# Query and key stripes filled by transfers within SBUF, with a new table of step offsets

### Which function is being tuned?

```python
def _L1_attn_ref(q, W_query, W_key, W_val, W_out):   # q: [16, 512, 128]
    norm = 1.0 / np.sqrt(KEY_DIM)                    # 16 heads, KEY_DIM 8
    Q = jnp.einsum('bsd,hdk->hbsk', q, W_query)
    K = jnp.einsum('bsd,hdk->hbsk', q, W_key)
    V = jnp.einsum('bsd,hdv->hbsv', q, W_val)
    scores = norm * jnp.einsum('hbqk,hbnk->hbqn', Q, K)
    attn = jax.nn.softmax(scores, axis=-1)
    heads = jnp.einsum('hbqn,hbnv->hbqv', attn, V)
    return jnp.einsum('hbqv,hve->bqe', heads, W_out)

xn = _layernorm(x, axis=-1)
x = x + _L0_attn_ref(xn, ...) * _silu(_L0_ffn_ref(xn, ...))   # recurrence; 2 of 8 experts
xn = _layernorm(x, axis=-1)
x = x + _L1_attn_ref(xn, ...) * _silu(_L1_ffn_ref(xn, ...))   # attention; 2 of 8 experts and a shared one
```

### What was edited?

The weights of queries and keys are first put into another order of columns (`aqk_sb`), so that the two groups of four heads that make one half stand interleaved in 16 partitions to a stripe. The stripes hold two groups (a duo) each instead of one. A stack step is now one for each half of the heads, on SyncE's queue: 24 transfers that move 16 partitions of 512 tokens each from `qk_hi` or `qk_lo` to 8 partitions of 2 x 512. The rows of ones in `ks` are set once at the start. The selection matrix, its load, its products and the copies out of the bank are gone. A product of scores takes 24 rows (26 for "soft") instead of 32. One ScalarE step of the first layer (the tanh of "finish") waits for a decay step more, and the table of single offsets is replaced for all engines, with `STACK_BEFORE` 14.0 instead of 7.92.

```diff
+Q_PARTS, K_PARTS = (0, 1, 0), (0, 0, 1)
+KROWS = DK * len(Q_PARTS)
-STACK_BEFORE = 7.92
+STACK_BEFORE = 14.0
 NUDGE = {
...
-        d[1, "stack", AQ, g] = max(start + every * fills_each * g - STACK_BEFORE, d[1, "qk", AK] + 0.1)
-        d[1, "stack", AK, g] = max(start + every * fills_each * g - STACK_BEFORE / 2, d[1, "qk", AK] + 0.2)
+        if g % 2 == 0:
+            d[1, "stack", g // 2] = max(start + every * fills_each * g - STACK_BEFORE, d[1, "qk", AK] + 2.0)
...
-        qs = sb("qs", [P, RING, T], F32R)
-        ks = sb("ks", [P, RING, T], F32R)
+        qs = sb("qs", [P, RING, 2, T], F32R)
+        ks = sb("ks", [P, RING, 2, T], F32R)
...
+        STACKED = 16 * 2 * HG * len(Q_PARTS)
...
+            def stack(s):                                  # SyncE
+                n, _, _, half = s
+                now = 2 * n + half
+                if now >= RING:
+                    n_old, half_old = divmod(now - RING, 2)
+                    old = (n_old, 1, "soft", 2 * half_old + 1, NT - 1, 0)
+                    b = fills(old)[0]
+                    sp.wait_ge(filled[b], fill(old, b))
+                for k, (dst, parts) in enumerate(((qs, Q_PARTS), (ks, K_PARTS))):
+                    sp.wait_ge(emptied[MISC[1]], fill((n, 1, "qk", AQ + k), MISC[1]))
+                    for j in range(HG):
+                        rows = slice(32 * j + 16 * half, 32 * j + 16 * half + 16)
+                        for i, part in enumerate(parts):
+                            first = 32 * j + DK * i
+                            sp.dma_start(dst[first:first + DK, now % RING].bitcast(F32),
+                                         (qk_hi, qk_lo)[part][rows, k, :].bitcast(F32)).then_inc(stacked[now % RING], 16)
...
                 elif kind == "qk":                          # TensorE
-                    mm(room(s, misc)[:], sq[:, which[0], :], xnT1[:], start=True, stop=True).then_inc(filled[misc], 1)
-                elif kind == "stack":
-                    k, g = which[0] - AQ, which[1]
-                    pe.wait_ge(emptied[MISC[1]], fill((n, 1, "qk", which[0]), MISC[1]))
...
-                    mm(ps[:], select_sb[:, 2 * k, g, :], qk_hi[:, k, :], start=True, stop=False)
-                    mm(ps[:], select_sb[:, 2 * k + 1, g, :], qk_lo[:, k, :], start=False, stop=True).then_inc(filled[misc], 1)
+                    mm(room(s, misc)[:], aqk_sb[:, which[0] - AQ, :], xnT1[:], start=True, stop=True).then_inc(filled[misc], 1)
                 elif kind == "smax":
...
-                    if (q, pair) == (0, 0):
-                        pe.wait_ge(emptied[MISC[1]], fill((n, 1, "stack", AK, g), MISC[1]))
+                    now = (NG * n + g) // 2
+                    if (q, pair) == (0, 0) and g % 2 == 0:
+                        pe.wait_ge(stacked[now % RING], STACKED * (now // RING + 1))
...
-                    if (k, pair) == (0, 1):                 # soft
+                    if pair == 1 and k < 2:
                         pe.wait_ge(mrow_in, 32 * (NG * n + g + 1))
...
+                    act.wait_ge(expd_done, 13 * n + LEVEL["cross128"])   # ScalarE, finish of layer 0
                     act.wait_ge(comb_math[0], 3 * (n + 1))
...
                 elif kind == "qk":                          # ScalarE
-                    A(qk_hi[:, k, :], content(s, misc)[:], ACT.Copy, scale=QSCALE[k]).then_inc(qkhi_done, 1)
-                elif kind == "stack":
-                    slot = (NG * n + which[1]) % RING
-                    free_slot(n, which[1])
-                    if which[0] == AQ:
-                        A(qs[:, slot, :], content(s, misc)[:], ACT.Copy).then_inc(emptied[misc], 1)
-                    else:
-                        A(ks[:, slot, :], content(s, misc)[:], ACT.Identity, bias=cols_sb[:, COL_KONE:COL_KONE + 1]).then_inc(emptied[misc], 1)
+                    ps = content(s, misc)
+                    if n > 0:
+                        for old in (2 * n - 2, 2 * n - 1):
+                            act.wait_ge(stacked[old % RING], STACKED * (old // RING + 1))
+                    A(qk_hi[:, k, :], ps[:], ACT.Copy, scale=QSCALE[k]).then_inc(qkhi_done, 1)
```

More of the change, by code:

```diff
@@ L133 @@
[L133 to L137, removed]
@@ L142 @@
[L142 to L146, removed]
@@ new lines @@
+        (0, 0, 'gate', 6): -4.397, (0, 0, 'gate', 7): 12.24, (0, 0, 'gate', 8): 2.805, (0, 0, 'gate', 9): 5.184, (0, 0, 'gate', 10): 4.484,
+        (0, 0, 'gate', 11): 2.656, (0, 0, 'level', 0): 3.675, (0, 0, 'level', 1): 2.593, (0, 0, 'level', 2): 4.555, (0, 0, 'level', 3): 9.416,
+        (0, 0, 'level', 4): 4.702, (0, 0, 'lora', 0): -6.951, (0, 0, 'lora', 1): -10.007, (0, 0, 'lora', 2): -4.764, (0, 0, 'lora', 3): -6.943,
+        (0, 0, 'lora', 4): -8.965, (0, 0, 'mixin'): -6.702, (0, 0, 'normT'): -16.527, (0, 0, 'pair'): -0.878, (0, 0, 'proj', 0): -9.64,
@@ new lines @@
+        (1, 0, 'level', 2): 7.048, (1, 0, 'level', 3): 9.74, (1, 0, 'level', 4): 6.902, (1, 0, 'lora', 0): -8.461, (1, 0, 'lora', 1): -2.245,
+        (1, 0, 'lora', 2): -0.487, (1, 0, 'lora', 3): -6.797, (1, 0, 'lora', 4): 4.076, (1, 0, 'mixin'): -16.129, (1, 0, 'normT'): -21.559,
+        (1, 0, 'pair'): 5.067, (1, 0, 'proj', 0): 1.146, (1, 0, 'proj', 1): -7.342, (1, 0, 'proj', 3): 5.75, (1, 0, 'route'): -22.137,
+        (1, 0, 'value'): 4.213, (1, 0, 'wkv'): -4.662, (1, 0, 'wkvT'): 1.484, (1, 0, 'wkvsum'): -3.729, (1, 1, 'attnv'): -7.739,
@@ new lines @@
+        (2, 0, 'level', 2): -4.384, (2, 0, 'level', 3): 1.462, (2, 0, 'level', 4): -1.717, (2, 0, 'lora', 0): 5.749, (2, 0, 'lora', 1): 5.151,
+        (2, 0, 'lora', 2): 1.569, (2, 0, 'lora', 3): -0.248, (2, 0, 'lora', 4): -0.977, (2, 0, 'mixin'): 0.063, (2, 0, 'normT'): -1.812,
+        (2, 0, 'pair'): 0.587, (2, 0, 'proj', 0): -0.926, (2, 0, 'proj', 1): 1.595, (2, 0, 'proj', 3): -0.938, (2, 0, 'rank'): 2.691,
[5 rows of a table added]
+        (2, 1, 'down', 2): 4.706, (2, 1, 'down', 3): 3.452, (2, 1, 'down', 4): -0.369, (2, 1, 'down', 5): 0.023, (2, 1, 'down', 6): 0.229,
@@ new lines @@
+        (2, 1, 'soft', 3, 2, 1): -2.734, (2, 1, 'soft', 3, 3, 0): 0.134, (2, 1, 'soft', 3, 3, 1): -1.837, (2, 1, 'up', 0): 4.429,
[5 rows of a table added]
+        (3, 0, 'finish'): -2.382, (3, 0, 'level', 0): 3.396, (3, 0, 'level', 1): 4.949, (3, 0, 'level', 2): 1.444, (3, 0, 'level', 3): 1.736,
+        (3, 0, 'level', 4): 0.837, (3, 0, 'lora', 0): 0.571, (3, 0, 'lora', 1): -0.54, (3, 0, 'lora', 2): 0.157, (3, 0, 'lora', 3): 0.111,
+        (3, 0, 'lora', 4): 0.914, (3, 0, 'mixin'): 0.769, (3, 0, 'normT'): 1.144, (3, 0, 'pair'): 0.124, (3, 0, 'proj', 0): -1.707,
@@ new lines @@
+        (4, 0, 'gate', 7): 2.666, (4, 0, 'gate', 8): -0.609, (4, 0, 'gate', 9): -1.56, (4, 0, 'gate', 10): -0.018, (4, 0, 'gate', 11): 2.201,
+        (4, 0, 'level', 0): 1.008, (4, 0, 'level', 1): -0.885, (4, 0, 'level', 2): -1.331, (4, 0, 'level', 3): 2.111, (4, 0, 'level', 4): 3.551,
+        (4, 0, 'lora', 0): 4.994, (4, 0, 'lora', 1): 4.157, (4, 0, 'lora', 2): -1.072, (4, 0, 'lora', 3): 1.309, (4, 0, 'lora', 4): -1.315,
+        (4, 0, 'mixin'): -2.081, (4, 0, 'normT'): -3.336, (4, 0, 'pair'): 1.077, (4, 0, 'proj', 0): -5.305, (4, 0, 'proj', 1): 0.685,
@@ new lines @@
+        (5, 0, 'level', 2): 1.613, (5, 0, 'level', 3): -0.238, (5, 0, 'level', 4): 2.537, (5, 0, 'lora', 0): 5.999, (5, 0, 'lora', 1): 4.685,
+        (5, 0, 'lora', 2): 5.502, (5, 0, 'lora', 3): 5.886, (5, 0, 'lora', 4): 1.042, (5, 0, 'mixin'): 2.435, (5, 0, 'normT'): -0.232,
+        (5, 0, 'pair'): 0.351, (5, 0, 'proj', 0): 3.677, (5, 0, 'proj', 1): 5.73, (5, 0, 'proj', 3): 0.225, (5, 0, 'route'): 1.491,
+        (5, 0, 'value'): -1.444, (5, 0, 'wkv'): -2.869, (5, 0, 'wkvT'): -6.191, (5, 0, 'wkvsum'): 0.444, (5, 1, 'attnv'): 2.97,
@@ L1004 @@
     },
     "sp": {
-        (0, 0, 'fetch', 0): np.float64(2.539), (0, 0, 'fetch', 1): np.float64(5.561), (0, 0, 'fetch', 2): np.float64(-1.9),
-        (0, 0, 'fetch', 3): np.float64(-18.963), (0, 0, 'fetch', 4): np.float64(-38.235), (0, 0, 'fetch', 5): np.float64(-14.922),
-        (0, 0, 'keep'): np.float64(-4.355), (0, 0, 'weights', 0): np.float64(-17.136), (0, 0, 'weights', 1): np.float64(-16.946),
-        (0, 0, 'weights', 10): np.float64(2.497), (0, 0, 'weights', 11): np.float64(-3.246), (0, 0, 'weights', 12): np.float64(-6.775),
@@ L1035 @@
-        (2, 0, 'fetch', 4): np.float64(9.855), (2, 0, 'fetch', 5): np.float64(-35.892), (2, 0, 'keep'): np.float64(9.992),
-        (2, 0, 'load'): np.float64(-18.338), (2, 0, 'weights', 0): np.float64(-6.76), (2, 0, 'weights', 1): np.float64(6.236),
-        (2, 0, 'weights', 10): np.float64(3.559), (2, 0, 'weights', 11): np.float64(0.703), (2, 0, 'weights', 12): np.float64(-1.616),
-        (2, 0, 'weights', 13): np.float64(-4.724), (2, 0, 'weights', 14): np.float64(-3.052), (2, 0, 'weights', 15): np.float64(-0.496),
@@ L1084 @@
-        (4, 1, 'weights', 6): np.float64(-3.335), (4, 1, 'weights', 7): np.float64(-1.003), (4, 1, 'weights', 8): np.float64(-10.699),
```

(125 more changed lines are left out.)

1410 lines of the change are left out of this document (473 added, 937 removed), and 61 rows, old and new, of the table NUDGE.

### What does the profiler show before the change?

How to read it: one execution, slowest core, us unless ns; L and a number is a source line. 1 busy time by engine, 2 the same in 40 slices (tenths; PEclk the granted TensorE clock), 3 DMA queues, 4 the chain that set the end, 5 groups by cost and what they waited for, 6 DMA issues and landing times. The chain is left out here.

```text
span 2438.9 us, 48854 instructions
## 1 busy us (share of the span) xinstructions
PE 2118.0 (87%) x16602; PEld 1357.5 (56%) x16602; DVE 1544.5 (63%) x3351; ACT 1154.7 (47%) x1877; POOL 1242.1 (51%) x1364
## 2 busy tenths in 40 slices
PE   2576899999899999998899989999899989898884
PEld 1463456566565655666565655656565656554452
DVE  2226576686758576776668586776768486665551
ACT  0122345555455545555455545554455545454442
POOL 3144617455753756555753756564753747434503
PEclk5776699999999999999999999998999899998797
DMA  3330132433333342534334332433333333331241
GB/s 113 114 94 14 50 93 94 132 102 117 117 110 109 108 117 89 146 97 120 111 113 117 104 114 88 138 100 115 109 113 112 98 118 93 114 90 39 61 137 53
DMA packets 308754, 248.16 MB, mean 102 GB/s; under 512 B 31040, under 2 KB 300064, under 8 KB 308512
## 3 DMA queue, kind: packets, MB, share of 16 engines
q1 hardware_dynamic: 292128, 211.46, 29.2%
q0 software_dynamic: 16384, 33.59, 4.7%
HBM read 195.77 MB, written 48.10 MB: 100 GB/s over the span
## 5 line engine op out<-in xcount | busy, mean ns | idle before, releaser
L2411 DVE TENSOR_REDUCE rowmax<-bank_s 128x2 f32<-128x1024 f32 x508 | 619.4, 1219 | 214.5 <-PE bank_s L1858 212.8
L2028 ACT ACTIVATE probs<-bank_st 128x1024 f32<-128x1024 f32 x508 | 518.9, 1022 | 303.5 <-PE bank_st L1876 300.3
L1698 PE MATMUL bank_x<-xT_sb,wbuf 128*128 128x128 f32 x2944 | 437.3, 292 | 58.2 <-DVE hid L2293 34.0
L1698 PEld LDWEIGHTS bank_x<-xT_sb,wbuf 128*128 128x128 f32 x2944 | 378.3, 198 | 175.0 <-DVE hid L2293 83.4
L2172 POOL DMA_INDIRECT yg<-ys_d,index x256 | 250.7, 979 | 273.4 <-issue 198.1
L1858 PE MATMUL bank_s<-ks,qs 32*128 32x512 f32 x1016 | 264.5, 516 | 21.9 <-DVE rowmax L2411 20.3
L2293 DVE SCALAR_TENSOR_TENSOR hid<-hid,bank_x 128x512 f32<-128x512 f32 x224 | 148.7, 664 | 204.2 <-ACT hid L1958 201.7
L1876 PE MATMUL bank_st<-qs,ks 32*128 32x512 f32 x1016 | 265.2, 517 | 10.9 <-ACT probs L2028 10.3
L1890 PE MATMUL bank_pv<-probs,v 128*32 128x512 f32 x2048 | 263.8, 635 | 4.2 <-ACT probs L2028 4.0
L2301 DVE TENSOR_TENSOR hid<-hid,bank_x 128x512 f32<-128x512 f32 x224 | 148.8, 664 | 143.7 <-PE bank_x L1698 118.1
L1716 PE MATMUL bank_x<-wbuf,hid 128*128 128x128 f32 x1472 | 218.5, 293 | 13.2 <-DVE hid L2301 13.0
(11 more groups left out here) (237 smaller groups left out, 3464.2 us busy)
## 6 DMA issues: line engine op xcount, KB each, us to landing
wbuf<-up SPq DMA_DIRECT2D x368, 128.0 KB
wbuf<-gate SPq DMA_DIRECT2D x368, 128.0 KB
wbuf<-down SPq DMA_DIRECT2D x368, 128.0 KB
xs_sb<-xs_d SPq DMA_DIRECT2D x80, 256.0 KB
ys_d<-y_sb SPq DMA_DIRECT2D x80, 256.0 KB, 3.0
xn<-x SPq DMA_DIRECT2D x16, 256.0 KB, 3.8
x<-x SPq DMA_DIRECT2D x16, 256.0 KB, 3.5
yg<-ys_d,index POOLq DMA_INDIRECT x256
```

Source lines behind the costliest of these rows:

```text
L1698: last = mm(ps[:, (FT * i + f) * P:(FT * i + f + 1) * P], wbuf[:, load % WRING, part, f * P:(f + 1) * P], rows, start=True, stop=True)
L2028: A(probs[:, pair_slot(n, g, k, pair)].rearrange("p i c -> p (i c)"), content(s, b)[:], ACT.Exp).then_inc(emptied[b], 1)
L2411: v.reduce_max(peaks[:, PAIR * pair:PAIR * pair + PAIR, q], ps, AX).then_inc(emptied[b], 1)
```

### What were the times without the change?

| | |
|---|---|
| time, median of 3 runs | 2451.52 us (2449.38 to 2457.73) |
| span of the profiled execution, first to last instruction | 2438.9 us; its own time was not kept apart from the three runs |
| granted TensorE clock, mean over the span | 0.922 |
| busy over the span: TensorE, VectorE, ScalarE, GpSimd | 2118.0, 1544.5, 1154.7, 1242.1 us |
| SyncE's queue, waits for TensorE before weight loads (L1601) | 714.1 us in 146 waits, longest 15.1 |
| SyncE's queue, waits for the row maximum (L1564) | 279.8 us in 33 waits, longest 81.6 |

### Faster or slower?

Slower: a run takes 8.4% more time than it did.

| | before | after |
|---|---|---|
| time, median | 2450.62 us (2449.38 to 2457.73, 4 runs) | 2656.77 us (2652.06 to 2657.52, 4 runs) |
| ratio to before | | 1.0836, 95% interval 1.0811 to 1.0862 |
| span of the profiled execution | 2438.9 us | 2655.5 us |
| mean granted TensorE clock | 0.922 | 0.857 |

What follows compares the result with a forecast made beforehand. The prediction took TensorE, 92% busy between 600 and 2000 us, to bound the kernel. 2451.5 us less 118.8 for the selection products gave 2333; about 30 us of waits and delays made it 2363 us, range 2315 to 2430.

Steps and rivals of the forecast that it cites:

- the 30 us that the forecast set aside for waits and delays: Whole kernel: about 30 us of gain lost to other engines' waits, weights delayed behind bursts and a new order not fitted everywhere.
- the selection products are worth their 118.8 us at the end: TensorE, stripe fills: removing 128 pairs at 0.928 us each saves 118.8 us, mostly off the end.
- SyncE has room: SyncE's queue: it waits over 1000 us in sum, so 768 added transfers, 415 to 460 us in all, fit.
- The length of a burst: SyncE's queue: 24 transfers a stack at 0.54 to 0.60 us each, estimated at 13 to 14.4 us.
- The way to the other side: Bursts delay weights or stripes; TensorE stalls 5 us at 32 stacks, 160 us, ending about 2493 us; slower: chance 0.14.
- The new table of offsets: Order of steps on all engines: not fitted everywhere, one part of the about 30 us of gain expected back as loss.

### Why was the prediction wrong?

The forecast was faster, 2363 us in a range of 2315 to 2430; measured were 2656.77 us, outside the range and on the other side. Of the 294 us between the two, about 134 are a gain that did not come: 119 us were expected from the removed products, and taking them out alone cost some 15 us. Most of the rest is what the bursts of transfers cost beyond the 30 us that the forecast set aside for waits and delays.

**The main cause.** The 768 new transfers are issued by SyncE in bursts of 24, each issue holds its queue 0.67 us, and a burst holds it 17 us. Weight loads and token fetches stand in the same queue in a fixed order and come late; TensorE waits, and after such waits its products run for a time at the lower clock (granted clock 0.51 for 17 us after one wait of 3.2 us). With the transfers left out after the third stack the changed kernel took 2477.8 us, with all of them sent where nobody waits for them 2658.6 us, and with the same bytes there in 6 transfers a stack instead of 24, 2481.7 us. So 170 to 180 us of the 206 come from the bursts' hold on the queue, and neither the bytes nor the wait for the stripes is needed for it. Between the changed kernel without the later transfers and with them TensorE's idle time rises from 328.5 to 438.0 us and its busy time from 2150.7 to 2217.5 us.

**The step that failed first: that the selection products are worth their 118.8 us at the end.** The forecast took 0.928 us a pair from the busy times of two groups, because TensorE was busy 92% of the time. With the products taken out of the kernel before and nothing added, the time was 2456.0 us, 0.6% more (0.2% to 1.0%). The instruction rows of the two profiles show where the gain went:

- Busy times of groups overlap. All groups of TensorE's products in the kernel before add up to 2585.1 us, while it is busy 2118.0: 467.1 us lie over one another. Without the products these are 2511.0 and 2091.5, 419.5 us. So 47.6 of the 113.1 us that the 122 removed pairs had in their groups were, by this account, covered by other products.
- The remaining products' groups grew by 39.0 us. The mean clock gives an estimate to set beside it: with only two levels, full and half, the time at half clock is 2 x (1 - 0.922) x 2438.9 = 380 us before and 2 x (1 - 0.908) x 2453.8 = 452 us without the products, and half of the difference is 36 us.
- Idle time rose from 320.9 to 362.3 us, 41.4 us, with longer waits for the other engines.

In sum -113.1 + 47.6 + 39.0 + 41.4 = +14.9 us, the difference of the two spans. An engine that is 92% busy was here not the only limit: what was taken from it had in part been covered already, and the rest came back as waits on the others and as slower products at a lower mean clock.

**That SyncE has room.** The forecast argued that SyncE waits over 1000 us in sum and named the fixed order only as a risk. SyncE's waits still add up to 1041.9 us in the changed kernel. The sum was no measure: what counted was how long one burst holds up the next weight load. The length of a burst was put at 13 to 14.4 us, from transfers of the kernel before that take 0.54 to 0.60 us; it is 17 us.

**The way to the other side.** It was named rightly, late weights or stripes behind the bursts, but priced at 2493 us with a chance of 0.14. It set 5 us of waiting at each of 32 stacks against a saving of 119 us that doesn't exist, and it left out the clock. The groups of TensorE's products, selection products aside, add up to 2464.3 us before and to 2602.6 us in the changed kernel, 138 us more. Not all of this is from the bursts: in the changed kernel without the later transfers they already add up to 2528.8 us, at a mean clock of 0.889. By the estimate from the mean clock, the time at half clock rises from 380 to 2 x (1 - 0.857) x 2655.5 = 759 us. The Trainium skill (TensorE: Matmul & The Clock Gate, Terms) puts the penalty of the time at a lowered clock as that time multiplied by one less the ratio; by that rule the 379 us more cost some 190 us. The trace shows less, 138 us: eight products took 2.07 us behind a wait against 1.16, 1.8 times as long and not twice.

**The new table of offsets.** The forecast feared that it was not fitted everywhere and counted it into 30 us of loss. With the transfers, the table before gave 2793.9 us, so the new one gives back 137 us; without the transfers the two tables took 2476.4 and 2477.8 us.

**What stays open.** Without the later transfers the changed kernel is at 1.0133 of the kernel before, and the kernel before without its products at 1.0058. The difference, under 1%, may lie in the new waits of ScalarE, in the setup or in the order; it was not taken apart. The removal of the products was measured in two orders of steps, that of the kernel before and that of the change; whether another order would bring some of the 119 us is not shown. The six larger transfers landed in tiles that nobody reads, so no run shows the change itself with few transfers. Whether the transfers would do well on another engine's queue was not tried.

### What carries over to other kernels?

Count a transfer by what it does to the queue that issues it: many small issues in a row delay everything behind them in that queue, however idle the queue is on average. Before work is taken off the busiest engine, leave that work out and measure, with nothing in its place; busy shares and group sums promised 119 us here, and the run gave none under the given order. A wait that heads the list need not be the cause: take it away by itself and see whether the time moves or only the name of the wait.

### What did the runs show of the hardware?

In the median, a transfer within SBUF of 16 partitions (32 KB) held SyncE 0.67 us and one of 64 partitions (128 KB) 0.60 us, while a 128 KB weight load held it 0.33 to 0.38 us; the cost of an issue did not grow with its size. The Trainium skill (DMA: Bandwidth & Descriptors, Rules for kernel authors) advises to coalesce many small transfers into a large one; the fall from 2658.6 to 2481.7 us at the same bytes agrees. The same page (Issuing engines are not separate DMA queues) calls the time that a sequencer takes to initiate a transfer usually small relative to the transfer itself. The profile doesn't give how long these transfers took to land, so the ratio isn't shown here; but the sum of that time over a burst, 17 us, was what cost.

A wait of 3.2 us was followed by 17 us at a granted clock of 0.51, in which TensorE's products took 1.6 to 1.8 times as long, so the trace charges that loss to the products and not to the wait. This is a part of why 117 us of added idle time went with 100 us of added busy time for less work; another part is the lower mean clock that the runs without the selection products show too, 0.889 and 0.908 against 0.922.
